# A graph network on one core: the second network's convolutions in high and low parts, and another order of bias and query loads

## What was changed

Each convolution's two weights get a high and a low part (WV and a new WN), made by ScalarE and VectorE during the norm rows and the propagation ahead. The node rows get their parts tile by tile: ScalarE copies tile i of T3 and T2 into a ring of two buffers for the high parts, VectorE subtracts for the low parts, two tiles ahead of TensorE, and TensorE makes 24 products of parts instead of 8 at full precision. In the third network the order of key moves changes, the condition rows of its values product are loaded later and lie elsewhere (so that the part of the first bias tile that is loaded last shrinks from 3976 to 1416 words for each partition), the first bias load waits for the values' bias row to be split, the second queries are asked for before the last key moves, and the second tile's biases wait for them. The parts of the second queries are made at the fifth and sixth step instead of the third and fourth.

```diff
-STACK_ORDER = [(1, 0), (1, 1), (0, 0), (1, 2), (0, 1), (0, 2)]
+STACK_ORDER = [(1, 0), (1, 1), (0, 0), (0, 1), (1, 2), (0, 2)]
...
+        CWS = [view(r + k * D, SK, D).bitcast(BF16) for k in (1, 0)]
+        SPLIT_WORDS = r + D - aR; r += 2 * D
         CWR = view(r, SK, 2 * D); r += 2 * D
         CWH, CWM = [view(r + k * D, SK, D).bitcast(BF16) for k in range(2)]; r += 2 * D
-        CWS = [view(r + k * D, SK, D).bitcast(BF16) for k in range(2)]; r += 2 * D
-        SPLIT_WORDS = r - aR
...
+        WN = Weight("WN", aR + 904 + 2 * D, aP + 2 * KC * D)
...
@@ sync
-            load(CWR, A["later_rows"][0], "cwr_in")
...
+            wait(sp, S["upd_done"], at("pre2")("upd_done"))
+            load(CWR, A["later_rows"][0], "cwr_in")
             load(WV.raw, A["w2"][2], "w2_in")
...
             wait(sp, S["yT_out"], at("qkv2")("yT_out"))
+            wait(sp, S["cws_ready"], at("qkv2")("cws_ready"))
             load_tile(sp, BIA[1]..., "bia_first")
...
             for i in range(NT):
                 if i >= 2:
                     wait(sp, S["max_ready"], t("max_ready"), BH * (i - 1))
+                if i == 1:
+                    sp.wait_ge(S["q_in1"], 64)
                 words = slice(0, SPLIT_WORDS if i == 0 else N * BH)
@@ gpsimd
             double_queries(0)
             move_keys(3)
-            move_keys(4)
-            gp.wait_ge(S["k_moved1"], 16 * KC * 3)
             gp.wait_ge(S["k_moved0"], 16 * KC * 2)
             double_queries(1)
+            move_keys(4)
             move_keys(5)
@@ vector
+            def conv_low(t, name, i):
+                for k, src in enumerate((T3, T2)):
+                    wait(v, S["cv_hi"], t("cv_hi"), 2 * i + k + 1)
+                    cs = slice(KC * k, KC * k + KC)
+                    v.tensor_tensor(CONV_LOW[name][i % 2][:, cs, :], src[:, :, i * P:(i + 1) * P], CONV_HIGH[i % 2][:, cs, :].bitcast(F32),
+                                    ALU.subtract).then_inc(S["cv_lo"], 1)
...
+                    if i + 2 < NT:
+                        conv_low(t, "conv1", i + 2)
...
-                    if third and n % heads == 3 and n < steps - heads:
+                    if third and n % heads == (3 if n >= heads else 5) and n < steps - heads:
                         double_parts(t, n // heads + 1)
@@ scalar
+            def conv_high(t, i):
+                if i >= 2:
+                    wait(act, S["upd_done"], t("upd_done"), i - 1)
+                for k, src in enumerate((T3, T2)):
+                    act.activation(CONV_HIGH[i % 2][:, KC * k:KC * k + KC, :], src[:, :, i * P:(i + 1) * P], ACT.Copy).then_inc(S["cv_hi"], 1)
@@ tensor
-                    rows_of(bank(i % 4), i, parts, row).then_inc(S["upd_done"], 1)
+                    out, high, low = bank(i % 4), CONV_HIGH[i % 2], lows[i % 2]
+                    for k, w in enumerate((WV, WN)):
+                        wait(pe, S["cv_lo"], t("cv_lo"), 2 * i + k + 1)
+                        for c in range(KC):
+                            cols = slice(c * D, (c + 1) * D)
+                            pe.matmul(out, high[:, KC * k + c, :], w.high[:, cols], start=(k + c == 0), stop=False)
+                            pe.matmul(out, high[:, KC * k + c, :], w.low[:, cols], start=False, stop=False)
+                            pe.matmul(out, low[:, KC * k + c, :], w.high[:, cols], start=False, stop=False)
+                    pe.matmul(out, BSEL, row, start=False, stop=True).then_inc(S["upd_done"], 1)
```

More of the change, by code:

```diff
@@ L94, in build @@
         XR = view(aP + 2 * KC * D, P, 6, D)
-        W1 = [view(aP + k * KC * D, 128, KC * D) for k in (0, 1, 2, 0)]
         LC = view(aLC, P, 2, N)
@@ L105, in build @@
         r = aR + 904
+        CWS = [view(r + k * D, SK, D).bitcast(BF16) for k in (1, 0)]
+        SPLIT_WORDS = r + D - aR; r += 2 * D
         CWR = view(r, SK, 2 * D); r += 2 * D
         CWH, CWM = [view(r + k * D, SK, D).bitcast(BF16) for k in range(2)]; r += 2 * D
-        CWS = [view(r + k * D, SK, D).bitcast(BF16) for k in range(2)]; r += 2 * D
-        SPLIT_WORDS = r - aR
         CONDS = view(r, SK, N // 2).bitcast(BF16)
         W32 = view(r, 128, 1024)
+        aDINV = r
         DINVB = view(r, 128, N); r += N
@@ L116, in build @@
         GB = view(r, P, 2, D); r += EC * BH
+        aNEG = r
         NEG = view(r, 128, NEG_ROW)
@@ L146, in build, with ring @@
         WO, WU, WD = WK, WQ, WV
+        WN = Weight("WN", aR + 904 + 2 * D, aP + 2 * KC * D)
+        def ring(name, at_):
+            return part(name, at_, 2 * KC * P).rearrange("p (c x) -> p c x", x=P)
+        CONV_HIGH = [ring("conv_high_0", aP + 3 * KC * D), ring("conv_high_1", aNEG)]
+        CONV_LOW = {"conv1": [ring(f"conv1_low_{k}", aW + 6 * N + 2 * KC * P * k) for k in range(2)],
+                    "conv2": [ring("conv2_low_0", aV + 2 * KC * D), ring("conv2_low_1", aDINV)]}
         WU2 = [Weight(f"WU{k}", aP + k * KC * D, aV + k * KC * D) for k in range(2)]
@@ L239, in clear_biases @@
             eng.dma_start(rows[:, a:a + n, :], NEG.unsqueeze(1).to_broadcast([128, n, NEG_ROW])).then_inc(S["bia_cleared"], 16)
-        names = """ends_in row0_in row0_ready attr_in edges_in noise_in zero_ready cnt_zeroed odd_zeroed neg_ready bia_cleared keyc_ready keyc_out keyb_in0 keyb_in1
+        names = """cv_hi cv_lo ends_in row0_in row0_ready attr_in edges_in noise_in zero_ready cnt_zeroed odd_zeroed neg_ready bia_cleared keyc_ready keyc_out keyb_in0 keyb_in1
             consts_ready gmax_ready gmax_all shift_ready exp_ready eq_ready eqd_ready grp_sum sums_out idx_ready
@@ L291, in build @@
         stage("prop1", grp_done=12, out_d=12)
-        stage("conv1", w0_in=16, w1_in=16, upd_done=NT, x_upd=NT)
+        stage("conv1", w0_in=16, w1_in=16, hi_ready=2, w_ready=2, cv_hi=2 * NT, cv_lo=2 * NT, upd_done=NT, x_upd=NT)
         norm_stage("mid1", "affine", batches=len(BATCHES), gb_in=32, vs_ready=NT)
         stage("prop2", grp_done=12, out_d=12)
-        stage("conv2", w0_in=16, w1_in=16, w2_in=16, w3_in=16, hi_ready=2, w_ready=2, upd_done=NT, x_upd=NT)
+        stage("conv2", w0_in=16, w1_in=16, w2_in=16, w3_in=16, hi_ready=4, w_ready=4, cv_hi=2 * NT, cv_lo=2 * NT, upd_done=NT, x_upd=NT)
         stage("pre2", pre_stats=len(BATCHES), pre_std=len(BATCHES), pre_rstd=len(BATCHES), pre_rows=NT)
@@ L437, in _ @@
                 wait(sp, S["upd_done"], t("upd_done"), NT)
-            load(W1[0], A["w1"][0], "w0_in")
-            load(W1[1], A["w1"][1], "w1_in")
+            load(WV.raw, A["w1"][0], "w0_in")
+            wait(sp, S["cws_ready"], at("pre1")("cws_ready"))
+            load(WN.raw, A["w1"][1], "w1_in")
             wait(sp, S["x_upd"], at("pre1")("x_upd"))
-            load(W1[2], A["w1"][2], "w2_in")
             load(GB[:, 0, :], A["l1_gamma"].to_broadcast([P, D]), "gb_in")
@@ L446, in _ @@
             wait(sp, S["upd_done"], at("mid1")("upd_done"))
-            load(W1[3], A["w1"][3], "w3_in")
+            load(WV.raw, A["w1"][2], "w2_in")
+            load(WN.raw, A["w1"][3], "w3_in")
             wait(sp, S["grp_done"], at("conv2")("grp_done"))
@@ L778, in last_update @@
                 scaled(norm_at, 2)
-            def first_conv(t, t_norm):
+            def conv_low(t, name, i):
[4 more added lines that the diff above has]
+                                    ALU.subtract).then_inc(S["cv_lo"], 1)
+            def first_conv(t, t_norm):
+                for k in range(2):
+                    v.wait_ge(S[f"ct_saved{k}"], 32 * NT // 2)
+                wait(v, S["out_d"], t("out_d"))
+                conv_low(t, "conv1", 0)
+                conv_low(t, "conv1", 1)
                 row = norm_turns(t_norm, "affine", slope=0.01, in_parts=False)
@@ L800, in first_conv, with take_scaled @@
                 row(9)
-            def take_scaled(t, counts=False):
+            def take_scaled(t, t_conv, counts=False):
                 g = 0
@@ L810, in take_scaled @@
                             turned_counts(g)
+                        if g in (5, 7):
+                            low_part((WV, WN)[g // 7], t_conv, g // 7)
                         g += 1
@@ L831, in again @@
                     statistics(t_norm, k, a, b)
+                wait(v, S["out_d"], t("out_d"))
+                conv_low(t, "conv2", 0)
+                conv_low(t, "conv2", 1)
                 for i in range(NT):
@@ L837, in second_conv @@
                     o = v.bn_stats(BN[:, i, :], X[:, i, :])
+                    if i + 2 < NT:
+                        conv_low(t, "conv2", i + 2)
                     if i == 2:
-                        low_part(WK, t, 0)
+                        low_part(WK, t, 2)
                     if i in (3, 7):
@@ L849, in second_conv @@
                     if i == 5:
-                        low_part(WQ, t, 1)
+                        low_part(WQ, t, 3)
                 step(o)
@@ L1282, in _ @@
                     update(at(f"down.{L}"), X, split_after={5: WQ}, norm_at=t, turn=turn)
-            take_scaled(at("prop1"), counts=True)
```

(67 more changed lines are left out.)

## The computation

```python
def _cheb_conv(x, src, dst, norm, W0, W1, b):
    def prop(h):
        return jax.ops.segment_sum(h[src] * norm[:, None], dst, num_segments=x.shape[0])
    out = x @ W0
    tx1 = prop(x)
    out = out + tx1 @ W1
    return out + b
...
# second network
h = _cheb_conv(x, src, dst, norm, W1_0, W1_1, b1)
h = _layer_norm(h, gamma, beta)
h = jnp.where(h >= 0, h, NEG_SLOPE * h)
out = _cheb_conv(h, src, dst, norm, W2_0, W2_1, b2)
...
# third network
z = _layernorm(x, ln_att_g, ln_att_b)
q = (z @ Wq.T + bq).reshape(n, H, D)
k = (z @ Wk.T + bk).reshape(n, H, D)
v = (z @ Wv.T + bv).reshape(n, H, D)
s = jnp.einsum('ehd,ehd->eh', q[src], k[dst]) / np.sqrt(D) + att_bias
```

## Where the time went without the edit

| what | before |
|---|---|
| median of 3 runs | 3183.55 us (3182.21 to 3183.76) |
| the profiled execution's own time | 3188.36 us |
| its span in the profile | 3186.5 us |
| PE busy | 2842.1 us (89%) |
| DVE busy | 1712.8 us (54%) |
| ACT busy | 1122.3 us (35%) |
| POOL busy | 819.4 us (26%) |
| granted TensorE clock, mean | 0.969 |

### One profiled run, no edit

The page is one execution under the profiler, slowest core; times in us unless marked ns, Lnnn a source line. Parts: engine busy times, 40 slices in busy tenths (PEclk is TensorE's granted clock), DMA queues, the critical chain, the costliest instruction groups (busy, mean ns, idle before and its releaser), DMA issues.

```text
span 3186.5 us, 41655 instructions
## 1 busy us (share of the span) xinstructions
PE 2842.1 (89%) x16876; PEld 2332.2 (73%) x16876; DVE 1712.8 (54%) x3312; ACT 1122.3 (35%) x1646; POOL 819.4 (26%) x596
## 2 busy tenths in 40 slices
PE   2787719999999999999999999999999699999998
PEld 2676519987889877899778997664548588886754
DVE  7896216667455475555654555524054477775332
ACT  0013216644355442454423554302023344443310
POOL 4888851012224420144120442110001100000000
PEclk9999959999999999999999999999999799998999
DMA  7432259761011111111110112520022665643130
GB/s 231 73 67 34 21 90 319 266 235 47 5 45 35 37 28 36 36 34 26 47 36 28 34 27 71 138 64 13 19 93 69 140 144 141 142 105 111 35 94 32
DMA packets 132765, 258.64 MB, mean 81 GB/s; under 512 B 82853, under 2 KB 85334, under 8 KB 126848
## 3 DMA queue, kind: packets, MB, share of 16 engines
q1 hardware_dynamic: 31905, 157.49, 17.9%
q0 software_dynamic: 94592, 72.52, 11.1%
q10 hardware_dynamic: 6078, 25.97, 2.2%
HBM read 163.39 MB, written 90.15 MB: 80 GB/s over the span
## 4 chain that ended last, share of the span: by engine, by line
PE 69%; DVE 13%; POOL 7%; issue 6%; DMA 3%; ACT 3%; ACTq 0%; POOLq 0%; DVEq 0%; SPq 0%
PE banks L1855 11%; PE banks L1755 8%; PE banks L1844 6%; PE banks L1931 5%; DVE arena L1060 4%; PE banks L1764 4%; PE banks L1766 3%; PE banks L1765 3%; PE banks L1774 3%; PE banks L1775 3%; PE banks L1776 3%; POOL cnt_odd L546 3%; PE banks L1822 2%; PE banks L1824 2%; PE banks L1823 2%
## 5 line engine op out<-in xcount | busy, mean ns | idle before, releaser
L1855 PE MATMUL banks<-arena 125*125 125x128 f32 (+1 forms) x4800 | 565.0, 274 | 0.0
L1855 PEld LDWEIGHTS banks<-arena 125*125 125x125 f32 x4800 | 549.2, 190 | 0.0
L1060 DVE CUSTOM_DVE_ANT_0 arena<-banks,arena 125x1250 f32<-125x1250 f32 x240 | 427.5, 1781 | 5.0 <-issue 4.7
L1844 PE MATMUL banks<-arena 125*125 125x125 f32 x2400 | 312.4, 279 | 120.8 <-ACT arena L1610 120.5
L571 POOL DMA_INDIRECT bia_tab<-arena x160 | 199.0, 1244 | 835.3 <-DVE arena L1034 792.7
L1844 PEld LDWEIGHTS banks<-arena 125*125 125x125 f32 x2400 | 290.6, 194 | 124.9 <-ACT arena L1610 124.9
L1603 ACT ACTIVATE arena<-banks 125x750 f32<-125x750 f32 x240 | 190.9, 795 | 507.8 <-PE banks L1844 503.8
L1610 ACT ACTIVATE arena<-arena 125x1250 f32<-125x1250 f32 x240 | 320.9, 1337 | 81.7 <-DVE arena L1063 81.2
L1755 PE MATMUL banks<-arena 128*125 128x512 f32 (+1 forms) x640 | 268.6, 571 | 5.7 <-DVE arena L967 3.2
L566 POOL DMA_INDIRECT arena<-bia_tab,arena x160 | 201.3, 1258 | 138.1 <-DMA bia_tab<-arena 95.4
L1968 PE MATMUL banks<-arena 125*125 125x25 bf16 (+1 forms) x1280 | 154.8, 262 | 88.7 <-DVE arena L1134 88.2
(11 more groups left out here) (275 smaller groups left out, 5204.7 us busy)
## 6 DMA issues: line engine op xcount, KB each, us to landing
bia_tab<-arena POOLq DMA_DIRECT2D x9, 5000.0 KB, 62.8
arena<-bia_tab SPq DMA_DIRECT2D x9, 4375.0 KB
arena<-in_w SPq DMA_DIRECT2D x32, 1024.0 KB, 5.0
arena<-lc_tab SPq DMA_DIRECT2D x30, 546.9 KB
arena<-key_dram SPq DMA_DIRECT2D x19, 500.0 KB, 4.1
cnt_tab<-arena ACTq DMA_DIRECT2D x1, 6187.5 KB, 28.1
cnt_odd<-arena ACTq DMA_DIRECT2D x1, 6187.5 KB, 42.4
cnt_tab<-cnt_odd POOLq DMA_DIRECT2D x10, 610.4 KB, 8.9
```

Source lines behind the costliest of these rows:

```text
L1060: v.tensor_tensor_reduce(out=pairs(PR[:, n % 2, :]), in0=halves(n % 2), in1=add, scale=1.0, scalar=-3.0e38, op0=ALU.add, op1=ALU.max, accu ...
L1844: o = pe.transpose(hv[:, j // 2, (j % 2) * P:(j % 2 + 1) * P], PR[:, n % 2, j * P:(j + 1) * P], IDENT[0:P, 0:P])
L1855: o = pe.matmul(bank(6 + i % 2)[:, h * dh:(h + 1) * dh], PT[:, n % 2, j * P:(j + 1) * P], V[:, j, h * dh:(h + 1) * dh], start=(j == 0), st ...
```

## Expected

TensorE was taken to set the pace in the second network's two convolutions. Their 27 us less 7 leave 20; with 19 at the third network's attention start, 39 us together give 3145 us, range 3133 to 3161 us.

## Measured

Faster: a run takes 0.97% less time than it did.

The changed kernel takes 3152.32 us (median of 4 runs, 3151.1 to 3157.24); the kernel before took 3183.66 us on the same chip (4 runs). The ratio is 0.9903, 95% interval 0.9886 to 0.992: 31.3 us less. The forecast was 3145 us, 3133 to 3161 us.

What follows compares the result with a forecast made beforehand.

Steps and rivals of the forecast that it cites:

- Attention start: Start of the third network's attention: holding back the big bias load, earlier second queries and bias tile gain 19 us for both parts.
- the transfer that waited 26 us behind the load: Third network's attention start: small queries transfer issued behind a 5 MB bias load, waited 26.00 us; the change should free 18 us.
- Pace of a convolution tile: Second network's two convolutions: a tile falls from 7.09 us to about 5.75 us, read off the third network's values product.
- What the convolutions keep: Both convolutions: twenty tiles times 1.34 us are 27 us; 7 us taken off for the split's work, 20 kept.
- for some tiles and at the end: Second convolution: VectorE, also making statistics, norms and weight parts, should now be late there; part of the 7 us taken off.
- the forecast's 1.3: Start of each convolution: it begins only after the first copy and subtraction, about 1.3 us.
- The strongest way to the other side: Convolutions and key moves: late subtractions and an early bias load put the end near 3190 us; slower given 0.03.
- its first term: Both convolutions: subtractions fall behind on VectorE, so TensorE waits over 2 us at each of twenty tiles.
- Its other half: Third network's attention start: the early bias load delays the key moves by the 20 us that the late one cost.

## Looking back

### Why the prediction was right, and where it missed

The kernel takes 31.3 us less (3152.32 against 3183.66 us). The main cause is at the start of the third network's attention: the second bias load, two transfers of 4375 and 507.8 KB, no longer runs beside the small moves of queries and keys. Without the wait that holds it back, and nothing else changed, the kernel took 3186.19 us against 3191.89 us of the kernel before on that chip, a ratio of 0.9988 and not 0.9903, and the small transfers landed after 25 to 27 us instead of 3 to 4. The second cause is the first convolution in parts: with the propagation behind it, that stretch of the timeline is 11.3 us shorter, and 10.1 to 11.3 us in the seven kernels that have these parts. No kernel had the first convolution put back alone.

- **Attention start, forecast 19 us, measured 18.5.** The forecast named the transfer that waited 26 us behind the load, freed 18 us for that, and the fifth head did follow the fourth after 4.9 us instead of 23. It hid two terms that cancel. The layout that lets more of the first bias tile go ahead gave 3.9 us: with order and load as before, and only the layout and the convolutions changed, the sixth head began 52.7 us after the last values tile, 56.6 before. The new order of moves costs 3.4 to 4.7 us: with the old order and the hold kept that stretch was 33.4 us, 38.1 in the changed kernel and down to 36.8 in three others with the same start. The hold and the later use of the query parts together gave 19.3 us in the old order. The forecast had said that the last keys for the first head come later and that the start may gain nothing; it also took asking for the second queries earlier as part of the gain. With the load held back they come soon enough in the old order. What making the query parts two heads later is worth was not tried by itself.
- **Pace of a convolution tile, forecast 5.75 us, measured 5.8.** Reading it off the values product, whose passes have the same form, was sound. A product at full precision cost 0.86 us of TensorE and a pass of parts 0.23, 3.7 times less, and three passes stand in for one product. The Trainium skill, "FP8 and Floating Point Precision", section "TensorE Precision Notes", has true FP32 as four passes through the array; the trace is close to it.
- **What the convolutions keep, forecast 20 us, measured 12.8.** This is the step that missed: "I take 7 us off and keep 20". The loss was 14 us of 27, and 11 to 12 of them lie in the second convolution, which kept 1.5 us of ten tiles times 1.29 in this pair of profiles. By the other kernels even that isn't certain: with its parts unaltered the stretch took 163.4 to 166.9 us. With that convolution alone back at full precision the stretch to the last values tile took 165.6 us, against 164.2 in the changed kernel and 165.8 before. The forecast had the right place, VectorE late "for some tiles and at the end", but priced it as a few waits. The start, which has to wait for the first copy and subtraction, cost 1.5 us there, near the forecast's 1.3; in the first convolution it cost 3.15, since TensorE's clock also fell behind its wait of 2.15 us. The forecast had no term for the clock. In the second convolution norm rows came so late that TensorE waited 2.6 us and then ran at half clock, 6.0 us in all; the last tile was taken 1.9 us late; and its save queued behind the second saves of four tiles, 2.1 us. Leaving out the subtractions gave 1.8 us back, and putting the last saves ahead of the others 2.2 us, each in the stretch from the first tile to the last statistics, at matched clocks. In the profile without subtractions 1.6 us went again behind the last statistics, where TensorE waited longer and then ran at a granted clock of 0.68; a kernel with all its subtractions showed the same once, so that part is open. The clock itself is worth 2.3 us between the first tile and the last statistics: the same code took 67.6 us at full clock and 69.9 at 0.74. The rest, mainly VectorE's waits for ScalarE and for the saves before the second round of statistics, was not taken apart.
- **The strongest way to the other side.** It had TensorE waiting over 2 us at each tile for subtractions, and key moves delayed by 20 us, and put the end near 3190 us; even if the 20 us only took the place of what the late load had cost, its first term (7.75 against 7.09 us for each of twenty tiles) alone gives about 3197. Those waits did not come: in the first convolution TensorE waited once, 2.2 us at the start, and VectorE still idled 1.85 to 3.24 us before five of the nine tiles behind the first. Its other half, key moves delayed by a bias load, is what the kernel without the hold showed, by 24 us, though by the second load and not by the early one that the forecast had in mind.
- **What was not forecast.** 2.0 us of the difference lie ahead of all that the change touches on TensorE's pace, and 2.2 us the other way behind it. They cancel and vary from profile to profile, by up to 8 or 9 us each; that they did so here is luck.

### What to carry to other kernels

A small transfer that something waits for should not be issued beside a load of megabytes that nobody needs yet. One wait that holds the load back was worth 24 us here, and the order among the small transfers only 3 to 5, with the wrong sign. Where a faster product shortens the time for each tile, list what else has to happen once for a tile or a batch (norms, a round trip through DRAM, a queue of saves), since that sets the end as soon as it no longer fits: the same change gave 10 to 11 us in one convolution with what follows it and about nothing to 2 in the other, which has a second norm behind it. And an engine that is made faster waits more: each new wait can bring a spell of half clock, 1.5 to 2.3 us apiece here.

### What the runs showed of the hardware

Small transfers on GpSimd's DMA queue landed 25 to 27 us after issue beside a load on the sync engine's queue, and 3 to 4 us without it. In that stretch the load's queue moved 308 packets for 5.71 MB (0.7 of them the rest of the first tile) and the small ones' queue 497 packets for 1.12 MB (queue, packets, MB, share of 16 engines; kernel without the hold, 2460 to 2500 us):

```profile
q1 hardware_dynamic: 308, 5.71, 62.0%
q0 software_dynamic: 497, 1.12, 16.0%
```

The Trainium skill, "DMA: Bandwidth & Descriptors", section "Queues, rings and completion order", says that each DMA engine goes round the queues that have work, one packet at a time. The rows fit this: if 497 small packets take turns with 308 large ones, the load is through before the small transfers are.

TensorE's clock fell to 1.2 GHz behind waits of 2 to 3 us in some executions (passes of parts 0.43 us apart) and stayed at 2.4 GHz (0.23 us apart) in others with the same code. At the start of the second convolution, behind a wait of 2.15 us, the first tile came after 9.7 us in four of the six kernels that make it in parts and after 8.2 us in two; at the start of the first one, behind a wait of the same length, it came after 9.7 us in all seven. From the second propagation to the last values tile, kernels that differ there only in the order of small transfers took 163.4 to 166.9 us. One profile therefore settles no difference below 3 us in such a stretch, unless the granted clocks match.
